# One gathered slot in 32 fetched row by row by SyncE and ScalarE, in two of the five walks of a graph network

**Profiler page.** The page is one execution under the profiler, slowest core; times in us unless marked ns, Lnnn a source line. Parts: engine busy times, 40 slices in busy tenths (PEclk is TensorE's granted clock), DMA queues, the critical chain, the costliest instruction groups (busy, mean ns, idle before and its releaser), DMA issues. The chain is left out here.

```text
span 11489.6 us, 121348 instructions
## 1 busy us (share of the span) xinstructions
PE 5241.0 (46%) x25191; PEld 4732.7 (41%) x25192; DVE 4155.5 (36%) x6326; ACT 1852.7 (16%) x4153; POOL 7838.6 (68%) x7979
## 2 busy tenths in 40 slices
PE   4444445844444464444444483333333225544442
PEld 4444444644444453444444252222222224444442
DVE  4555322122222243222222532222222266666666
ACT  0111000100000000000000212222222124444443
POOL 7777776277777736777777007777777747777776
PEclk7667666566666686666666655555555566666666
DMA  4222221222222212222222004444444342222222
GB/s 91 54 54 54 56 53 48 58 53 53 53 53 53 53 27 66 53 53 53 53 53 52 0 24 112 115 115 118 115 115 118 98 79 54 54 54 54 54 54 51
DMA packets 787649, 740.57 MB, mean 64 GB/s; under 512 B 354228, under 2 KB 631532, under 8 KB 787148
## 3 DMA queue, kind: packets, MB, share of 16 engines
q0 software_dynamic: 254016, 522.34, 18.7%
q1 hardware_dynamic: 467122, 174.14, 6.3%
q10 hardware_dynamic: 66432, 43.11, 1.2%
HBM read 601.97 MB, written 137.01 MB: 64 GB/s over the span
## 5 line engine op out<-in xcount | busy, mean ns | idle before, releaser
L533 PE MATMUL ps<-ring,onehot 128*128 x18880 | 3736.9, 382 | 4116.6 <-SPq L307 3039.1
L533 PEld LDWEIGHTS ps<-ring,onehot 128*128 128x128 f32 x18880 | 3529.9, 290 | 4323.3 <-issue 4323.3
L443 POOL DMA_INDIRECT ring<-z_rows,idx_ring x1568 | 1742.4, 1111 | 1056.4 <-DMA z_rows<-acc 578.8
L443 POOL DMA_INDIRECT ring<-h_rows,idx_ring x1568 | 1479.5, 944 | 724.0 <-issue 477.3
L443 POOL DMA_INDIRECT ring<-x_rows,idx_ring x1568 | 1479.4, 943 | 665.7 <-issue 477.6
L443 POOL DMA_INDIRECT ring<-wh_rows,idx_ring x1568 | 1480.7, 944 | 599.5 <-issue 472.7
L443 POOL DMA_INDIRECT ring<-in_x,idx_ring x1568 | 1484.1, 946 | 479.0 <-issue 476.4
L1000 DVE SCALAR_TENSOR_TENSOR onehot<-key,first_node,ps 128x1024 f32<-128x1024 f32 x1180 | 1509.0, 1279 | 796.6 <-issue 770.0
L1012 DVE TENSOR_TENSOR acc<-acc,ps 128x129 f32 x1180 | 337.9, 286 | 3448.1 <-PE ps L533 3447.5
L1369 DVE TENSOR_TENSOR_SCAN work<-onehot,work 128x1024 f32<-128x1024 bf16 x195 | 458.5, 2351 | 1752.7 <-ACT onehot L865 1752.7
L536 PE MATMUL ps<-ident,ring 128*128 128x128 f32 x1568 | 385.9, 428 | 1520.2 <-SPq L307 1520.2
(11 more groups left out here) (158 smaller groups left out, 3107.9 us busy)
## 6 DMA issues: line engine op xcount, KB each, us to landing
max_rows<-ring SPq DMA_DIRECT2D x196, 512.0 KB, 4.8
onehot<-starts_dram SPq DMA_DIRECT2D x196, 256.0 KB, 3.7
ring<-in_x,idx_ring POOLq DMA_INDIRECT x1568
ring<-h_rows,idx_ring POOLq DMA_INDIRECT x1568
ring<-x_rows,idx_ring POOLq DMA_INDIRECT x1568
ring<-z_rows,idx_ring POOLq DMA_INDIRECT x1568
ring<-wh_rows,idx_ring POOLq DMA_INDIRECT x1568
idx_ring<-in_src SPq DMA_DIRECT2D x784, 4.0 KB, 1.6
```

The lines of the kernel that those rows point to most:

```text
L443: pool.indirect_dma_start(ring[:, r * J + j, 0:cols], None, table[q], bass.IndirectOffsetOnAxis(idx_ring[:, r, j:j + 1], 0)).then_inc(gath ...
L533: return nc.tensor.matmul(o, lhsT, rhs, start=start, stop=stop)
```

**Starting point.**

| what | value |
|---|---|
| time, median of 3 runs (lowest to highest) | 11495.36 us (11489.2 to 11572.54) |
| the profiled execution: time / span of its trace | 11491.31 us / 11489.6 us |
| busy over the span: PE / PEld / DVE / ACT / POOL | 46% / 41% / 36% / 16% / 68% |
| 1,000 us inside SAGE2 (3,000 to 4,000 us): bytes moved, busy share of the DMA engines | 53 GB/s, two tenths |
| the same stretch: SyncE waiting for gathers to land | 937.4 us in 101 waits |
| granted TensorE clock, 2,500 to 4,500 us | 0.68 |

**Task.**

```python
def _mean_aggregate(x, src, dst, num_nodes):
    msg = x[src]
    summed = jax.ops.segment_sum(msg, dst, num_segments=num_nodes)
    cnt = jax.ops.segment_sum(jnp.ones_like(dst, dtype=x.dtype), dst, num_segments=num_nodes)
    return summed / jnp.maximum(cnt, 1.0)[:, None]
...
    x = jax.nn.relu(_sage_conv(node_fts, src, dst, W1_l, b1, W1_r, n))
    x = jax.nn.relu(_sage_conv(x, src, dst, W2_l, b2, W2_r, n))
...
    aggr = jax.ops.segment_sum(x[src], dst, num_segments=x.shape[0])
    h = (1.0 + eps) * x + aggr
```

**Modification.** In SAGE2 and GIN, from the second lap on, GpSimd leaves out gather 7 of ring slot 2. Its 128 rows are fetched by 128 plain DMAs of one row each. SyncE issues 64 of them (partitions 0 to 63) in batches of 22, 21 and 21, placed between its announcements. ScalarE issues the other 64 in two batches of 32. Both load the 64 indices of a lap into an SBUF row of their own, read them into registers, wait with `slot_free` until the slot may be refilled, and address the table by register. SyncE waits for all 128 (`helped`) before it announces the chunk of slot 2. The host cuts the needed indices out of `src` as the input `help_src`.

```diff
@@ -49,6 +49,13 @@
 
 SAGE1, SAGE2, GIN, EDGE, GAT = range(5)
 
+HELPED = (SAGE2, GIN)
+HELP_R, HELP_J = 2, J - 1
+SP_BATCHES = (22, 21, 21)
+SP_ROWS = sum(SP_BATCHES)
+ACT_BATCHES = (32, 32)
+assert SP_ROWS + sum(ACT_BATCHES) == P
+
 WALKS_BEFORE = {SAGE1: 0, SAGE2: 1, GIN: 2, GAT: 3}
...
@@ -252,6 +261,36 @@
         idx_src = {q: by_chunk(A["src"]) for q in (SAGE1, SAGE2, GIN, EDGE)}
         idx_src[GAT] = by_chunk(col_dram)
         table = {SAGE1: A["x"], SAGE2: h1_rows, GIN: x1_rows, EDGE: z_rows, GAT: wh_rows}
+
+        full_sum = J * LAPS
+        helped_sum = J + (J - 1) * (LAPS - 1)
+
+        def gathers_before(q, r):
+
+            return sum(helped_sum if w in HELPED and r == HELP_R else full_sum for w in range(q))
+
+        def gathers_to(q, r, lap):
+
+            per_lap = J - 1 if q in HELPED and r == HELP_R else J
+            return 16 * (gathers_before(q, r) + J + per_lap * lap)
+
+        def slot_free(engine, q, lap):
+
+            n = engine.value_load(steps_to[0:1, 0, ds((lap - 1) * RING + HELP_R, 1)], min_val=1, max_val=STEPS)
+            engine.wait_ge(S["steps_done"], n + WALKS_BEFORE[q] * STEPS)
+            engine.sem_inc(S["settled"], 1)
+
+        def help_rows(engine, which, q, rows, first, p0):
+
+            _, at = nc.values_load_multi_w_load_instructions(
+                rows[0:1, first[0]:first[1]], engines=[which], min_val=0, max_val=NODES - 1)
+            for i, node in enumerate(at):
+                p = p0 + first[0] + i
+                engine.dma_start(ring[p:p + 1, HELP_R * J + HELP_J, 0:D], table[q][ds(node, 1), :]
+                                 ).then_inc(S["helped"], 16)
+
+        def stage_help(engine, rows, lap, at, s):
+            engine.dma_start(rows[0:1, :], A["help_src"][ds(lap, 1), at]).then_inc(S[s], 16)
 
         def settle(engine):
...
@@ -303,7 +342,7 @@
 
             def announce(q, r, lap):
 
-                sp.wait_ge(gathered[r], 16 * J * (q * LAPS + lap + 1))
+                sp.wait_ge(gathered[r], gathers_to(q, r, lap))
                 sp.sem_inc(S["chunks_here"], 1)
...
@@ -313,6 +352,45 @@
                         stage_idx(q, r, (lap + 1) * RING + r)
                 for r in range(RING):
                     announce(q, r, LAPS - 1)
+
+            def feed_helped(q):
+
+                before = HELPED.index(q) * (LAPS - 1)
+                ends = [sum(SP_BATCHES[:i + 1]) for i in range(3)]
+                parts = [(e - n, e) for e, n in zip(ends, SP_BATCHES)]
+
+                def rows(i):
+                    help_rows(sp, mybir.EngineType.SP, q, sp_help, parts[i], 0)
+
+                def first_rows(lap):
+                    sp.wait_ge(S["sp_help_here"], 16 * (lap + before))
+                    settle(sp)
+                    slot_free(sp, q, lap)
+                    rows(0)
+
+                def lap_of(lap, last=False):
+                    for r in range(RING):
+                        if r == HELP_R:
+                            sp.wait_ge(S["helped"], lap * (16 * P) + before * (16 * P))
+                            settle(sp)
+                        announce(q, r, lap)
+                        if not last:
+                            stage_idx(q, r, (lap + 1) * RING + r)
+                        if r < HELP_R:
+                            rows(r + 1)
+                        if r == HELP_R and not last:
+                            stage_help(sp, sp_help, lap + 1, slice(0, SP_ROWS), "sp_help_here")
+                    if not last:
+                        first_rows(lap + 1)
+
+                stage_help(sp, sp_help, 1, slice(0, SP_ROWS), "sp_help_here")
+                for r in range(RING):
+                    announce(q, r, 0)
+                    stage_idx(q, r, RING + r)
+                first_rows(1)
+                with sp.Fori(1, LAPS - 1) as lap:
+                    lap_of(lap)
+                lap_of(LAPS - 1, last=True)
...
@@ -346,10 +424,10 @@
 
             sp.wait_ge(stored["sage1"], 16 * GROUPS)
             load(Yn[:, :, :], h1_rows.rearrange("(b p) f -> p b f", p=P), "h1_loaded")
-            feed_gathers(SAGE2)
+            feed_helped(SAGE2)
 
             first_idx(GIN)
-            feed_gathers(GIN)
+            feed_helped(GIN)
 
             first_idx(EDGE)
...
@@ -437,9 +515,11 @@
             pool.iota(iota_i[:, :], [[1, STEPS]], base=0, channel_multiplier=0).then_inc(S["iotas"], 1)
             pool.iota(part_i[:, :], [[1, 1]], base=0, channel_multiplier=1).then_inc(S["iotas"], 1)
 
-            def gather_chunk(q, r):
+            def gather_chunk(q, r, first=False):
                 cols = ROW if q == GAT else D
                 for j in range(J):
+                    if q in HELPED and r == HELP_R and j == HELP_J and not first:
+                        continue
                     pool.indirect_dma_start(
                         ring[:, r * J + j, 0:cols], None, table[q],
...
@@ -780,6 +860,30 @@
                 at = slice(i * 2 * LOT, (i + 1) * 2 * LOT)
                 bring(X[:, at, :], A["x"].rearrange("(b p) f -> p b f", p=P)[:, at, :], "consts_loaded",
                       steps=3 + 2 * i)
+
+            def help_gathers(q):
+
+                before = HELPED.index(q) * (LAPS - 1)
+                at = slice(SP_ROWS, P)
+                act.wait_ge(stored["sage1"], 16 * GROUPS)
+                if q == GIN:
+                    act.wait_ge(S["x1_out"], 16 * LOTS)
+                stage_help(act, act_help, 1, at, "act_help_here")
+
+                def lap_of(lap, last=False):
+                    act.wait_ge(S["act_help_here"], lap * 16 + before * 16)
+                    settle(act)
+                    slot_free(act, q, lap)
+                    done = 0
+                    for n in ACT_BATCHES:
+                        help_rows(act, mybir.EngineType.Activation, q, act_help, (done, done + n), SP_ROWS)
+                        done += n
+                    if not last:
+                        stage_help(act, act_help, lap + 1, at, "act_help_here")
+
+                with act.Fori(1, LAPS - 1) as lap:
+                    lap_of(lap)
+                lap_of(LAPS - 1, last=True)
 
             def halves(t, stage):
...
@@ -814,6 +918,7 @@
             send(starts_dram.rearrange("(p t) -> p t", p=P), starts_row, "starts_ready", 1, "starts_out")
 
             dense(copy_turned("sage1", 2 * G), use_sage1)
+            help_gathers(SAGE2)
             grouped(act, copy_turned("sage2", 2 * G))
             root()
             with act.Fori(0, LOTS) as m:
@@ -821,6 +926,7 @@
                 act.dma_start(x1_rows.rearrange("(m b p) f -> m p b f", b=LOT, p=P)[ds(m, 1), :, :, :]
                               .rearrange("o p b f -> p (o b) f"),
                               X[:, ds(m * LOT, LOT), :]).then_inc(S["x1_out"], 16)
+            help_gathers(GIN)
             grouped(act, copy_turned("gin1", G))
             root()
 
...
@@ -1484,6 +1590,8 @@
     arrays = {
         "x": np.concatenate([x, np.zeros((NODES - N_NODES, D), x.dtype)]),
         "src": np.concatenate([src, pad]),
+        "help_src": np.ascontiguousarray(
+            np.concatenate([src, pad]).reshape(LAPS, RING, P, J)[:, HELP_R, :, HELP_J]),
         "dst_before": np.concatenate([np.full(1, -1, dst.dtype), dst, pad]),
         "W1_l": flat(L0_gnn_W1_l), "W1_r": flat(L0_gnn_W1_r),
         "W2_l": flat(L0_gnn_W2_l), "W2_r": flat(L0_gnn_W2_r),
```

More of the change, by code:

```diff
@@ L173, in gnn @@
         sampf = sb("sampf", [P, 2])
+        sp_help = sb("sp_help", [1, SP_ROWS], i32)
+        act_help = sb("act_help", [1, P - SP_ROWS], i32)
         srow = sb("srow", [1, CHUNKS], i32)
@@ L237, in gnn @@
             samples_loaded keys_loaded edges_loaded marks_loaded consts_loaded iotas ready_consts sort_out sort_in
-            sort_flipped sort_turned sorted_out counted_mm tables_mm tabled src_tables_mm src_tabled chunks_here onehot_ready steps_done acc_done
+            sort_flipped sort_turned sorted_out counted_mm tables_mm tabled src_tables_mm src_tabled sp_help_here act_help_here helped chunks_here onehot_ready steps_done acc_done
             dve_chain act_chain pool_turn degrees_ready starts_ready starts_out h1_loaded first_words first_idx_ready words_loaded words_ready sorted_samples
@@ L450, in gathers @@
                         pool.wait_ge(idx_here[r], 16 * (q * LAPS + 1))
-                    gather_chunk(q, r)
+                    gather_chunk(q, r, first=True)
                 if q != EDGE:
```

**Predicted.** GpSimd's gathers were taken to keep setting the pace, at a new lap of 38.7 us. Of 120 us saved, some 10 us were lost to late rows: 11495 - 110 = 11385 us, range 11362 to 11850 us.

**Effect.** The edit cost 21.3% of the run time.

The changed kernel takes 13962.94 us (median of 4 runs, 13915.93 to 14004.02); the kernel before takes 11492.41 us beside it. The ratio is 1.2128 (95% interval 1.2055 to 1.2201): 2470 us slower, or 25.7 us for each of the 96 laps touched. The profiled execution spans 13922.4 us, with a granted clock of 0.629 (0.644 before).

What follows compares the result with a forecast made beforehand.

Steps and rivals of the forecast that it cites:

- GpSimd's pace is what the gather taken away shortens: Second and third walk: back-to-back gathers of 1.25 us set the 40.0 us lap; dropping one in 96 laps saves 120 us.
- A one-row DMA costs SyncE about what a small load costs it: On SyncE: a one-partition load of the same 512 B held it 0.24 us, 0.28 with its gap.
- A row costs 0.38 to 0.50 us: On SyncE: one row with register load and address arithmetic, likeliest 0.44 us, so 28 us for 64 rows.
- The rows form a loop of 8.5 us plus 64 rows: Slot 2's announcing, consuming, refilling and landing, plus other SyncE work: 8.5 + 28 = 36.5 us, under the new 38.7 us lap.
- SyncE's other work: In the rows' loop on SyncE: about 1 us a lap, part of the 8.5 us.
- It ends slower if a row costs over 0.50 us: Rows then set the pace: at 0.55 us the lap is 43.7 us, total 11850 us; slower by over 1% had chance 0.34.

**Why the prediction was wrong.**

The change lets SyncE and ScalarE fetch, row by row, one gather in 32 that GpSimd had issued, in each of 96 laps (a lap is four chunks of edges, 32 gathers, 40.0 us before). Forecast were 11385 us, a gain of 110 us; measured were 13962.94 us, a loss of 2470 us, outside the range.

**The main cause: on SyncE, putting a row's address into a register and checking its range costs more (0.44 us) than issuing its DMA (0.40 us), and SyncE does it one value after another.** Its lap became 65.7 us long, and TensorE waited 708 us of 1,000 for its announcements. With the same 128 one-row DMAs in a lap, but with addresses from the loop counter, so that nothing is read or checked, the kernel took 11353.69 us against 11475.05 us before. With the indices loaded but their range checks left out, it took 12083.96 us. So the checks, with the code they add to the loop, cost 1879 us. Taking away the loads as well gives another 730 us (12083.96 - 11353.69); they take 10.6 us of SyncE's lap, 1014 us in 96 laps, but not all of it counts, since below 38.7 us a lap GpSimd sets the pace. Less the 121 us won, the two make 2488 us, the distance from the changed kernel to the 11475.05 us that the kernel before took beside these runs (2470 us to the 11492.41 us beside the changed kernel). Some of the loads' cost is where they start: with SyncE's 64 rows in batches of 32, 16 and 16, so that all loads were short ones, the kernel took 13407.58 us, 555 us less than the changed one.

Point by point:

- *GpSimd's pace is what the gather taken away shortens, by 96 x 1.25 = 120 us.* Right: with the addresses from the loop counter, a lap is 38.63 us and the kernel 121 us faster than before.
- *A one-row DMA costs SyncE about what a small load costs it, 0.24 us and gaps.* Right for the DMA itself, which takes 225 ns in the median. With its two register operations and gaps it is 0.40 us, not 0.28 (21 in 8.41 us). 64 of them are 25.6 us and fit in a lap.
- *A row costs 0.38 to 0.50 us, "with its register load and address arithmetic", likeliest 0.44.* This step failed. The DMAs it was taken from had a fixed address or one from a counter already in a register; none had a value loaded for it. 0.44 us leaves 0.16 us for loading, checking and address arithmetic beyond the 0.28 us of a small load. A row cost SyncE 0.40 us for the DMA with its address arithmetic, 0.275 us for the range check and 0.165 us for its share of the load: 0.84 us. The range check, the largest of what was missing, stood nowhere in the estimate.
- *The rows form a loop of 8.5 us plus 64 rows, to be compared with 38.7 us.* The form held. With 0.84 us it gives 8.5 + 53.8 = 62.3 us, where one lap of the changed kernel took 65.15 us. From the announcement of slot 2 to the next load passed 5.6 us (5.5 forecast) and from the last row to the announcement 1.4 us (2 forecast), but SyncE's other work took 4.4 us where 1 was allowed. Of these 4.4 us, 2.5 us passed behind the loop's branch, which is explained by the loop's code being fetched anew in each lap: without the checks 0.3 us passed there, and in 1,000 us of the walk no packet of instructions was fetched any more, against 75.
- *It ends slower if a row costs over 0.50 us.* This was the way it went, and slower by over 1% had been given a chance of 0.34, but it was priced at 0.55 us a row, 11850 us, and the range ended there. The same formula with 0.84 us gives 11495 + 96 x (62.3 - 40.0) = 13636 us, most of the loss.
- ScalarE wasn't treated apart. With its 64 rows alone and none on SyncE, the kernel took 12631.24 us, with 51.2 us a lap: one half alone was already too much. SyncE's half alone was not run.

The price could have been bounded from the trace of the kernel before. GpSimd reads one value into a register before each refill there (line 463, in four of the five walks; queue, operation, count, shortest/median/longest in ns):

```profile
L463 POOLq FUSED_REGOPS  x1536: 46/119/176, 36.0 to 11328.4; - x192
L463 POOLq TENSOR_LOAD <-steps_to x768: 283/291/505, 36.1 to 11328.0; - x192
L463 POOLq SEQ_ASSERT  x768: 18/18/28, 36.9 to 11328.6; - x192
```

One value took a load of 291 ns, two register operations of 119 ns and an assertion of 18 ns (medians): some 0.55 us without gaps, more than a whole row had been given. Even where a load is shared by 21 values, an operation and an assertion are left for each, 0.14 us without gaps, and that alone nearly uses up the 0.16 us.

**What to carry to other kernels.**

Before an idle engine is given row-by-row work, price one row as its sequencer runs it: load, range check, address arithmetic, issue and the gaps between, all serial and none of them counted as busy. Take the price from an instruction that does the same thing, not from a DMA whose address is already at hand. Where an engine also makes announcements that others wait for, its lap has to stay under the pace with room to spare, since from there every further microsecond is paid in full, lap after lap (25.7 us a lap and 2470 us in 96 laps here).

**What the runs showed of the hardware.**

- A load of several words from SBUF into SyncE's registers took 1.15 us for 16, 1.63 us for 22 and 1.88 us for 32 words where it started at a multiple of 16 B in its tile, and 4.46 us for 21 and 4.67 us for 22 words where it didn't (starts at byte 0, 128, 176 and 192 against 88 and 172; no others were seen, so another rule of the start may fit as well). The Trainium skill, page "Runtime: NRT & Kernel Launch", section "Instruction fetch mechanics", puts a TENSOR_LOAD at about 200 ns a register even in bulk; the page describes loads from HBM, these came from SBUF. The trace agrees for the starts off 16 B (4.67 us for 22, 0.21 us each), but not for the others (1.63 us for 22, 0.07 us each), and there the measurement decides.
- A range check on a loaded value cost SyncE's sequencer 147 + 18 ns and about 0.11 us of gaps, 0.275 us in all, against 0.40 us for the DMA it guards.
- More code in a loop can make its branch expensive: on SyncE 2.5 us with 128 more instructions (the checks) in the loop and 0.3 us without them, while the instructions fetched over the whole program fell from 6.14 to 0.42 MB on the queue that fetches them. Length alone doesn't decide it: ScalarE's loop, the same code in both walks, passed its branch in 0.3 us in the one and in 2.4 us in the other.
- SyncE issued one-row DMAs of 512 B every 0.40 us, ScalarE at the same rate beside it (32 in 12.66 us), and GpSimd's gathers kept their 1.25 us.
